# Splitting the first recurrence between GpSimd and VectorE ahead of the third q/k stage, with that stage cut from four chunks to two

### What is the reference?

```python
x = x + attn(cond(x, itok_B_1_198, cond_weights), ...)
x = x + ffn(cond2(x, ...), ...)

# attn, for each sample of T = 32 tokens:
conv = silu(sum(w[j] * padded[:, j:j + T] for j in range(4)))   # on the q, k and v projections
q, k = l2norm(q), l2norm(k)
beta = sigmoid(b_raw); decay = exp(-exp(A_log) * softplus(a_raw + dt_bias))
def step(state, inp):
    q_t, k_t, v_t, b_t, d_t = inp
    state = state * d_t
    delta = (v_t - einsum('bhi,bhij->bhj', k_t, state)) * b_t
    state = state + einsum('bhi,bhj->bhij', k_t, delta)
    return state, einsum('bhi,bhij->bhj', q_t, state)
y = o * silu(z)
y = y * rsqrt(mean(y * y) + 1e-6) * norm_w
out = einsum('btv,ov->bto', y, W_out)
```

### Which lines change?

The number of chunks of the third q/k stage that run in front of the periods falls from 4 to 2 (AHEAD). VectorE's share of the first recurrence stands ahead of this stage instead of behind it, and covers the second value head of the steps below 23 instead of 18. The other edits follow from the two chunks: the q/k weights for the head three periods on are split at slots 10 and 11 (NEW_QK is 12) instead of 6 and 7, the pieces of a head's solve come up at slot 15 instead of 11, and the load of q/k weights 3 is issued after the first mixing matrix. Period 13 has q/k work in slots 0 to 11 instead of 0 to 7, by the unchanged function half_in.

```diff
--- before.py
+++ after.py
@@ -30,7 +30,7 @@
 FF = 1024
 FT = FF // P
 NU = NV * NCH
-AHEAD = 4
+AHEAD = 2
 EARLY = 2 * NCH + AHEAD
 
 
@@ -203,7 +203,7 @@
         EXP_SLOT = 1
         N_POW = 4
         BEFORE_CAUSE = -1000.0
-        FIRST_SPLIT = 18
+        FIRST_SPLIT = 23
 
         BEFORE_STEPS = 1 + N_POW + 2 + 2 + 2 + 2 + 2
         N_PARTS = BEFORE_STEPS + 2 * STEPS + 1
@@ -212,7 +212,8 @@
 
         SLOT_NS, BARE_SLOT_NS, SPLIT_NS, POW_NS = 6200, 4900, 750, 3000
         DECAYED = 1 + N_POW + 2 + 2 + 2
-        PRODS_SLOT = 11
+        PRODS_SLOT = 15
+        NEW_QK = 2 * (NCH - AHEAD)
         HALF_NS = (2200, 1250)
         PIECE_NS = ([750] + [POW_NS] * N_POW + [HALF_NS[h] * 3 // 5 for h in range(2)] + [HALF_NS[h] for h in (0, 1, 0, 1)]
                     + [750] + [HALF_NS[h] for h in range(2)] + [500 + 7 * r * (T - r) for r in range(T - 1, 0, -1)]
@@ -240,7 +241,7 @@
                 if j == PRODS_SLOT and i + 2 < NKH:
                     waiting = waiting + pieces_of(i + 2)
                 room = (SLOT_NS if half_in(i, j) else BARE_SLOT_NS) - SPLIT_NS * len(quarters_in(i, j))
-                if i < NKH - 3 and j in (6, 7):
+                if i < NKH - 3 and j in (NEW_QK - 2, NEW_QK - 1):
                     room -= SPLIT_NS
                 mine = []
                 while waiting and (room >= waiting[0][2] // 2 or (j == NU - 1 and waiting[0][0] == i + 1)):
@@ -409,7 +410,6 @@
             load_qk(2)
             sp.wait_ge(diff_ready, 1)
             load_decays(1)
-            load_qk(3)
             products(NCH)
             sp.wait_ge(solve_chain, 1 + DECAYED)
             load_prods(1)
@@ -417,6 +417,7 @@
             load_betas(1)
             sp.wait_ge(zero_mix, 1)
             load_mix_parts(0)
+            load_qk(3)
             for i in range(NKH - 1):
                 load_vz(i + 1)
                 if i + 2 < NKH:
@@ -673,8 +674,8 @@
                 for j in range(NU):
                     if j % NV == 0 and not (first and j == 0):
                         rstd_of(i * NCH + j // NV - 1)
-                    if n_qk == NCH and j in (6, 7):
-                        qk_rest_half(i + 3, j - 6)
+                    if n_qk == NCH and j in (NEW_QK - 2, NEW_QK - 1):
+                        qk_rest_half(i + 3, j - (NEW_QK - 2))
                     for a in quarters_in(i, j):
                         vz_rest_quarter(i + 1, a)
                     for kk, n in dealt[i, j]:
@@ -1255,8 +1256,8 @@
                     done = half_of(i, j, n_qk, n_before)
                     if done:
                         silu_half(*done)
-                    if n_qk == NCH and j in (7, 8):
-                        taps_of_half(i + 3, j - 7)
+                    if n_qk == NCH and j in (NEW_QK - 1, NEW_QK):
+                        taps_of_half(i + 3, j - (NEW_QK - 1))
                     if not (first and j == 0):
                         y_parts(s - 1, 1 - v)
                     if not (last and j == NU - 1):
@@ -1265,8 +1266,8 @@
                         square_q(done[0], 0)
                     if c < n_qk:
                         tap_half(i * NCH + (EARLY + c), v)
-                    if n_qk == NCH and j in (6, 7):
-                        qk_high_half(i + 3, j - 6)
+                    if n_qk == NCH and j in (NEW_QK - 2, NEW_QK - 1):
+                        qk_high_half(i + 3, j - (NEW_QK - 2))
                     if j in (1, 2) and not first:
                         wo_high(i, j - 1)
                     v_to_tokens(s)
@@ -1535,11 +1536,12 @@
             stage1(3, 2)
             gate_sums()
             stage1(5, NCH - 5)
-            stage1(NCH, AT_ONCE)
+            stage1(NCH, NCH)
+            help_solve(0)
+            stage1(2 * NCH, AHEAD)
             dve.wait_ge(wvz_ready, 4)
             wo_rest()
             conv_v(0, 0)
-            help_solve(0)
             run_periods(dve, period)
 
             def mask_adapters():
```

### What did one profiled run look like?

How to read it: one execution, slowest core, us unless ns; L and a number is a source line. 1 busy time by engine, 2 the same in 40 slices (tenths; PEclk the granted TensorE clock), 3 DMA queues, 4 the chain that set the end, 5 groups by cost and what they waited for, 6 DMA issues and landing times.

```text
span 2443.6 us, 70820 instructions
## 1 busy us (share of the span) xinstructions
PE 2359.7 (97%) x29120; PEld 2045.0 (84%) x29120; DVE 1905.7 (78%) x3291; ACT 1413.9 (58%) x2649; POOL 1771.4 (72%) x1696
## 2 busy tenths in 40 slices
PE   7749999999999999999999999999999999899999
PEld 6538888888888888888888888888888888788888
DVE  4777888889888989898989898989898788632221
ACT  4846666666666666666666666666665554323232
POOL 2488988998787878787878888888888862332222
PEclk9889999999999999999999999999999999999999
DMA  4221202121212121211111121212121111000000
GB/s 126 64 66 31 67 25 66 27 65 27 65 27 63 26 64 28 60 31 55 37 51 41 50 42 50 42 50 41 46 39 46 29 36 64 1 9 17 9 17 18
DMA packets 238914, 105.02 MB, mean 43 GB/s; under 512 B 218129, under 2 KB 227089, under 8 KB 234129
## 3 DMA queue, kind: packets, MB, share of 16 engines
q1 hardware_dynamic: 170880, 83.13, 12.5%
q10 hardware_dynamic: 67584, 17.05, 3.0%
q0 software_dynamic: 144, 0.52, 0.1%
HBM read 61.08 MB, written 39.58 MB: 41 GB/s over the span
## 4 chain that ended last, share of the span: by engine, by line
PE 93%; POOL 2%; issue 2%; ACT 1%; DVE 1%; DMA 1%; SPq 0%; POOLq 0%; ACTq 0%; DVEq 0%
PE psW L888 15%; PE psA L755 15%; PE psB L755 15%; PE psS L755 12%; PE psO L878 11%; PE psT L858 5%; PE psW L960 4%; PE psR L869 3%; PE psR L803 2%; PE psA L960 2%; PE psB L960 2%; PE psR L960 2%; PE psS L960 2%; PE psR L809 1%; POOL solve L289 1%
## 5 line engine op out<-in xcount | busy, mean ns | idle before, releaser
L1417 DVE SCALAR_TENSOR_TENSOR conv<-psA,taps_v,conv 128x496 f32<-128x496 f32 (+2 forms) x768 | 546.6, 712 | 11.2 <-ACT conv L1175 0.7
L1453 DVE SCALAR_TENSOR_TENSOR acc<-psW,rstd,acc 128x256 f32<-128x256 f32 x1024 | 424.1, 476 | 119.7 <-PE psW L888 73.2
L289 POOL TENSOR_TENSOR solve<-solve,step_tmp 128x62 f32<-128x62 f32 (+17 forms) x496 | 443.2, 894 | 38.9
L1417 DVE SCALAR_TENSOR_TENSOR conv_half<-psS,taps_qk,conv_half 128x496 f32<-128x496 f32 (+2 forms) x648 | 460.9, 711 | 8.3 <-ACT conv_half L1183 0.6
L287 POOL TENSOR_TENSOR step_tmp<-solve 128x62 f32<-128x62 f32 (+17 forms) x496 | 411.7, 830 | 32.0
L888 PE MATMUL psW<-wo_hi,y_halves 128*128 128x256 f32 x2048 | 399.5, 292 | 3.6 <-DVE acc L1453 3.6
L649 POOL TENSOR_TENSOR rstd<-ms,half 128x8 f32<-128x8 f32 x128 | 209.5, 1637 | 231.3 <-ACT ms L1210 231.3
L888 PEld LDWEIGHTS psW<-wo_hi,y_halves 128*128 128x128 f32 x2048 | 316.4, 190 | 4.2 <-DVE acc L1453 4.1
L878 PE MATMUL psO<-mixbuf,vtok 128*128 128x128 f32 x2048 | 285.7, 283 | 27.0 <-issue 25.0
L878 PEld LDWEIGHTS psO<-mixbuf,vtok 128*128 128x128 f32 x2048 | 256.0, 192 | 46.3 <-issue 30.9
L888 PE MATMUL psW<-wo_lo,y_halves 128*128 128x256 f32 x1024 | 290.5, 284 | 0.0
(11 more groups left out here) (283 smaller groups left out, 5545.7 us busy)
## 6 DMA issues: line engine op xcount, KB each, us to landing
prods_d<-rows ACTq DMA_DIRECT2D x128, 130.0 KB, 2.7
solve<-prods_d SPq DMA_DIRECT2D x16, 1040.0 KB, 4.8
mix_d<-solve SPq DMA_DIRECT2D x16, 1024.0 KB, 3.9
mixbuf<-mix_d SPq DMA_DIRECT2D x128, 112.0 KB, 2.9
wvz_in<-in_w_vz SPq DMA_DIRECT2D x16, 516.0 KB, 3.9
wqk_in<-in_w_qk SPq DMA_DIRECT2D x16, 260.0 KB, 3.2
acc<-in_x SPq DMA_DIRECT2D x8, 512.0 KB, 7.1
wo_in<-in_w_o SPq DMA_DIRECT2D x16, 256.0 KB, 4.2
```

The lines of the kernel that those rows point to most:

```text
L289: lambda: eng.tensor_tensor(rows_, rows_, tmp, ALU.subtract))
L1417: return dve.scalar_tensor_tensor(d, s, w[:, TAPS - 1 - j:TAPS - j], d, ALU.mult, ALU.add)
L1453: last = dve.scalar_tensor_tensor(acc[:, quad + q, :], psWv[:, q, :], rstd[:, u // NV % 2, par, q:q + 1], acc[:, quad + q, :], ALU.mult, A ...
```

### How long did it take before?

| | before |
|---|---|
| device time, median of 3 | 2447.49 us (2445.65 to 2448.99) |
| profiled execution | 2445.37 us, span 2443.6 us |
| TensorE busy | 2359.7 us, 97% |
| VectorE busy | 1905.7 us, 78% |
| GpSimd busy | 1771.4 us, 72% |
| ScalarE busy | 1413.9 us, 58% |
| TensorE busy, 150 to 180 us | 7.90 of 30 us, granted clock 0.71 |
| TensorE busy, 180 to 200 us | 15.51 of 20 us, granted clock 0.75 |
| TensorE busy, 1200 to 1336 us | 136.00 of 136 us, granted clock 1.00 |
| TensorE busy, 1936 to 2070 us | 134.00 of 134 us, granted clock 1.00 |

### What was expected?

TensorE was taken to bound the kernel through the head periods, the first head's recurrence in front of them. Terms: -5.5 + 7 + 13 = +14.5 us, giving 2462 us, between 2453 and 2469.

### Did it help?

Slower: a run takes 1.6% more time than it did.

The changed kernel takes 2487.14 us (2485.90 to 2488.44), the kernel before 2446.57 us beside it: a ratio of 1.0164, with a 95% interval of 1.0152 to 1.0177. It is 40.6 us slower.

The account below looks back on a forecast made before the run.

Parts of the forecast that it names:

- The last head: Slot 15 of period 14 takes steps 5 to 1 and the closing scale; TensorE gets its matrix late, stalling 13 us.
- Two chunks moved to period 13: In period 13, four more slots carry a projection, 7.76 us full against 5.98 us bare: 7 us on TensorE's path.
- Elsewhere four slots fit: Outside the bare slots, GpSimd's pieces dealt four slots later still fit; no cost was put in the sum.
- The front: Before the head periods, VectorE's help from step 22 on shortens the first head's recurrence: a gain of 5.5 us.
- the price of the load of head 1's products: In front, this load comes just ahead of the first matrix's store on the same queue and takes back some gain.
- the application follows as soon as the matrix is there: In front, the first application comes 11.7 us after the closing scale's start, which moves from 172.20 to near 166 us.
- The strongest counter-case: GpSimd runs ahead of its slots, last matrix in time: only +1.5 us, 2449 us; same 0.15, faster 0.05.

### Why was the prediction wrong?

The prediction said 14.5 us slower, 2462 us; the kernel became 40.6 us slower. Its direction and two of its terms hold. One term has the wrong sign (a gain of 5.5 us in front of the head periods, where 4.2 us were lost), and the largest was put at nothing: 16.0 us in the full periods. (A period works one head in 16 slots; in a full one the slots also carry q/k work for later heads.)

**The main cause.** A head's pieces of the recurrence are dealt to GpSimd from slot 15 on instead of slot 11. This alone, put into the kernel before, made it 28.8 us slower (2473.24 us). It acts mainly in two ways: the last head's matrix comes late (15.3 us in that run), and the exponentials of the decays move to the end of the period (9.2 us in the twelve full periods of that run, 16.0 us with all of the change; what makes the difference was not shown).

**The last head, predicted as a stall of 13 us: right.** By the dealing rule, slot 15 of period 14 takes steps 5 to 1 and the closing scale. TensorE waited 12.98 us for the matrix, and the slot took 21.61 instead of 6.41 us, 15.2 us more, as TensorE went on at a lower clock (0.68 over that slot); the 2.2 us beyond the wait were not in the prediction. With steps 9 to 1 of this head left out the slot took 6.38 us, and the kernel was 14.8 us faster than with the change.

**Two chunks moved to period 13, predicted as 7 us: right.** The slots of period 13 that carry the added q/k work, from the application of slot 7 to that of slot 12, before and after (length first):

```profile
1853.90:1884.96 31.06, 31.06 (x437) 27.10 (x436) 26.34 (x49) 15.95 (x30) 24.79 (x30) 1.00 0.22 75
```

```profile
1875.82:1913.99 38.17, 38.13 (x590) 33.25 (x588) 33.98 (x62) 22.24 (x41) 35.53 (x38) 1.00 0.04 9
```

They take 7.1 us more. That the whole stretch from slot 2 of period 13 to slot 0 of period 15 also rose by 7.0 us, from 193.41 to 200.42, is in part luck: new waits of TensorE for VectorE in period 14 (0.69 and 1.22 us) stand against a wait of 1.79 us in period 13 that shrank to 0.86. With the later dealing alone, no chunk moved, the stretch took 197.12 us.

**"Elsewhere four slots fit": the step that failed most.** The prediction asked whether GpSimd has room for its pieces in the full periods, and it has. It did not follow what else the dealing moves, and so put this term at nothing. The exponentials are put three slots behind the last piece at most, so from period 3 on they went from slot 11 to slot 15 (in periods 0 and 1 they stood there before, in period 2 in slot 13). They bring two table loads and hold ScalarE for over 4 us, at the end of a period. ScalarE and then TensorE of the changed kernel at such a place (timelines), and TensorE's windows behind it:

```profile
810.10 1.28 ACT L1247 ACT_TABLE_LOAD   x1
811.40 1.58 ACT L1247 ACTIVATE solve<-solve 128x1024 f32<-128x1024 f32 x2
813.00 1.28 ACT L1283 ACT_TABLE_LOAD   x1
...
816.80 0.43 PE L870 MATMUL psR<-ones,ysq 128*32 128x1 f32 x31
818.73 0.43 PE L870 MATMUL psR<-ones,ysq 128*32 128x1 f32 x33 [1.51 <-issue]
```

```profile
816.00:818.00 2.00, 1.23 (x96) 1.15 (x96) 1.97 (x3) 2.00 (x4) 1.49 (x1) 1.00 0.03 8
818.00:820.00 2.00, 1.27 (x39) 1.25 (x39) 1.96 (x5) 0.51 (x3) 0.50 (x1) 0.89 0.04 8
820.00:822.00 2.00, 2.00 (x11) 2.00 (x11) 1.40 (x2) 0.63 (x1) 2.00 (x2) 0.50 0.29 66
822.00:824.00 2.00, 2.00 (x11) 1.82 (x10) 0.66 (x2) 0.67 (x2) 2.00 (x1) 0.75 0.00 0
```

At the end of four of the twelve full periods TensorE stops for 1.49 to 1.69 us in the next slot 0, in the middle of its sums (the matmuls of one column on the squares of y), and behind three of these stops it runs for some microseconds at half its clock. The other periods are longer by less than 1 us each. Over twelve full periods this was 16.0 us. With the exponentials of heads 2 to 15 replaced by copies that need no table, these periods took 1489.68 us, as before the change, and the kernel was 17.1 us faster than with it. Two table loads and about as much work put into slot 15 of the kernel before cost 6.3 us in these periods, with the dealing left alone. The Trainium skill (ScalarE: Activation LUTs, What ACT_TABLE_LOAD costs) gives about 1283 ns for such a load; the trace agrees, with 1.28 us for each of the two. What TensorE waits for in its sums has no releaser in the profile, but the trace's records of DMA packets narrow it down. The queue that the page lists as

```profile
q8 instruction: 222, 3.64, 0.6%
```

brings a block of 16 KB for some 250 of TensorE's instructions, and so seems to be TensorE's own supply. At each of the four stops the load of such a block started only 0.7 to 0.9 us before the last matmul ahead of the stop (at 816.17 us for the stop at 817.23). With the exponentials replaced by copies, the load at the same instructions started 3.6 to 3.9 us before that matmul, and TensorE did not stop there. So the stops are most likely waits for instructions whose block was loaded late, behind the table loads. Not settled are why the block comes late, and why slot 15 is dearer than slot 11, where a stop of this kind (1.33 us) came once in these periods.

**The front, predicted as a gain of 5.5 us: wrong sign.** The recurrence did get faster, as forecast: the closing scale ended at 170.28 us, with a program that was 1.8 us late from the start. But from its first step to the first application of the matrix 69.54 us passed instead of 65.35, a loss of 4.2 us. The first step that failed is the price of the load of head 1's products. The prediction named it and took it as small. That load waits for the rows of a chunk that ScalarE handles only after VectorE's first chunk behind the help, and the help ended late, at about 166 us; so it was issued at 173.77 us, directly ahead of the store of the first matrix, and this store took 10.9 instead of 4.0 us. With the store and the load of the matrix issued first the application started at 184.08 us, 63.4 us behind the first step, 6.1 us less than with the change; the kernel gained 3.2 us, within the overlap of the intervals, as head 1's products came late instead. The second step that failed is that the application follows as soon as the matrix is there. Even with the store first it came only 1.9 us sooner behind the first step than before, not 5.5: TensorE then did not wait for the matrix, but its own projections for the first slot began only at about 170 us, after a wait of 26.8 us that ended with VectorE's first chunk behind the help. With VectorE's help put back behind two chunks the distance was 66.0 us: the new order was a loss, and the smaller number of chunks no gain.

**The strongest counter-case,** GpSimd running ahead of its slots so that the last matrix is in time, did not come. In period 14 GpSimd was busy for 93.95 of the 102.00 us up to the end of the last closing scale (1939.95 to 2041.95 us), so it had almost no idle time in which to run ahead, and the matrix was late by 12.98 us.

Together, in the profiled executions: 5.9 us ahead of the periods (1.8 of them not the change's), 16.0 in the full periods, 7.0 in the stretch with the moved chunks, 15.2 for the last matrix, less 1.8 in the tail: 42.3 us.

### What carries over to other kernels?

When a change shifts work along a fixed schedule, list everything that the schedule places, on every engine, and look at each at its new place: here the exponentials and table loads of an engine with 57% busy time cost more than the chunks that were moved. Follow the shift to the end of the program, where slots are shorter and the last piece has no later work to hide behind. Where one queue carries a store that the next stage waits for, look at what is issued just ahead of it, and at what holds that back.

### What did the runs show of the hardware that was not expected?

A wait of about 1.5 us can cost twice its length: behind the wait of 1.51 us at 817 us the granted clock fell to 0.50, which is 1.2 GHz, in the next stretch (820 to 822 us) and was full again from 824 us on. A wait of 1.49 us at the same kind of place (1443.55 us), and one of 1.33 us in the kernel before (776 us), left the clock at 1.00.

VectorE is slower in the recurrence while GpSimd works beside it. Two operations, of 1024 and of 256 elements a partition, overlapped in the changed kernel:

```profile
144.83 2.52 POOL L479 TENSOR_TENSOR wvz_lo<-wvz_in,wvz_hi 128x1024 fp32r<-128x1024 f32 x1
```

```profile
145.18 2.44 DVE L290 TENSOR_TENSOR solve<-solve,step_tmp 128x256 f32<-128x256 f32 x1
```

VectorE's subtraction took 2.44 us, where the subtractions next to it took 0.74 and 0.83 us, and it ended 0.27 us behind GpSimd's split. A subtraction of 87 elements took 0.47 us beside GpSimd here, and 0.25 us in the kernel before, where GpSimd had ended its own steps. The 22 steps of the help took 31 us; how much of that is this effect was not shown. The Trainium skill (SBUF — State Buffer, SBUF: two separate sides) describes the port pair shared by the two engines as an exclusive lock, held for a whole instruction; the trace agrees in this place. VectorE's split of the output weights took 608 ns on average in the kernel before and 1621 ns in the changed one; that this is the same effect is likely, but was not shown apart.
